# A gated layer, two attention fronts and the return path of a mixture of experts, restaged

**Profiler page.** One profiled execution on the slowest core, in us unless ns is written; L12 is line 12 of the kernel. 1 busy time (PEld: TensorE's weight loads), 2 busy tenths in 40 slices (PEclk: granted clock), 3 DMA queues, 4 the chain that ended last, 5 costly groups with the idle time before them and its releaser, 6 DMA issues. The chain is left out here.

```text
span 2721.1 us, 27760 instructions
## 1 busy us (share of the span) xinstructions
PE 2032.7 (75%) x7846; PEld 1094.0 (40%) x7870; DVE 1375.3 (51%) x2147; ACT 1171.1 (43%) x2797; POOL 608.3 (22%) x464
## 2 busy tenths in 40 slices
PE   5683997985798868786871899934366989987576
PEld 3251443432333434343441466612133555554255
DVE  4356112015444289627752000047876888887534
ACT  3562222143333348424740111114556777876323
POOL 1010000002000142133214000050004988881000
PEclk8896998997898989898995899955656999997787
DMA  2000000000000100000003222130003210200100
GB/s 90 0 0 0 0 31 0 0 16 31 0 0 16 62 1 1 16 0 0 1 1 117 77 93 93 47 94 0 0 3 62 62 33 30 62 1 1 64 16 32
DMA packets 28495, 78.62 MB, mean 29 GB/s; under 512 B 3551, under 2 KB 14312, under 8 KB 24696
## 3 DMA queue, kind: packets, MB, share of 16 engines
q1 hardware_dynamic: 20520, 62.94, 7.1%
q0 software_dynamic: 3072, 8.39, 1.1%
q10 hardware_dynamic: 4802, 6.02, 0.7%
HBM read 62.45 MB, written 14.89 MB: 28 GB/s over the span
## 5 line engine op out<-in xcount | busy, mean ns | idle before, releaser
L1837 PE MATMUL banks<-dbl,consts 128*128 128x512 f32 x512 | 242.6, 597 | 2.1 <-ACT a L1888 1.2
L1089 ACT ACTIVATE hid<-banks,neg 128x128 f32<-128x128 f32 x512 | 180.2, 380 | 140.2 <-DVE neg L1113 121.4
L1937 DVE TENSOR_TENSOR_SCAN hid<-banks,hid 128x1024 f32<-128x1024 f32 x86 | 196.5, 2285 | 20.6 <-ACT banks L1871 15.1
L1881 ACT ACTIVATE dbl<-banks,dbn 128x256 f32<-128x256 f32 x384 | 154.9, 478 | 83.7 <-PE banks L1828 83.7
L183 POOL TENSOR_TENSOR x<-h 128x512 f32<-128x512 f32 x32 | 39.5, 1266 | 621.4 <-POOLq L63 421.2
L1828 PE MATMUL banks<-consts,hid 128*128 128x128 f32 x688 | 100.0, 281 | 41.0 <-DVE hid L1937 23.4
L175 PE MATMUL banks<-hid,consts 128*128 128x512 f32 x240 | 113.6, 629 | 17.5 <-ACT hid L193 17.5
L187 ACT ACT_TABLE_LOAD x15 | 19.2, 1283 | 241.6 <-PEq L63 241.6
L313 PE MATMUL banks<-x,weights 128*128 x256 | 115.0, 608 | 10.4 <-ACTq L325 5.6
L1828 PEld LDWEIGHTS banks<-consts,hid 128*128 128x128 f32 x688 | 81.0, 143 | 94.7 <-DVE hid L1937 52.2
L1379 PE MATMUL banks<-w,hid 128*128 128x256 f32 x512 | 119.1, 386 | 0.0
(11 more groups left out here) (418 smaller groups left out, 4294.0 us busy)
## 6 DMA issues: line engine op xcount, KB each, us to landing
w<-in_moe SPq DMA_DIRECT2D x16, 1024.0 KB
x<-b_rows SPq DMA_DIRECT2D x32, 256.0 KB, 3.2
weights<-in_L_ffn SPq DMA_DIRECT2D x1, 4104.0 KB, 12.6
weights<-in_L_ffn SPq DMA_DIRECT2D x2, 2048.0 KB, 7.7
rows_in<-c SPq DMA_DIRECT2D x2, 2048.0 KB, 9.5
c<-rows_in SPq DMA_DIRECT2D x8, 512.0 KB, 8.9
rows_out<-d ACTq DMA_DIRECT2D x8, 512.0 KB, 9.6
scale<-b_rows SPq DMA_DIRECT2D x16, 256.0 KB, 3.2
```

The source lines that it names most:

```text
L1089: ins = nc.scalar.activation(e[:, c, h * N:(h + 1) * N], src[:, h], ACT.Exp, bias=neg[:, c, h:h + 1], accum_out=tot[:, c, h:h + 1])
L1837: mm = nc.tensor.matmul(yT[a], k.const("ident"), zT[i % 2][:, 2 * a:2 * a + 2].rearrange("p b m -> p (b m)"), start=n == 0, stop=n == ST - 1)
L1881: ins = nc.scalar.activation(zT[i % 2][:, b], hT[u][:, t * C:(t + 1) * C], ACT.Copy, scale=dbn[:, g * BG + b, ST + n:ST + n + 1])
L1937: v.tensor_tensor_scan(fold(h), fold(dA[i % 2]), fold(h), 0.0, ALU.mult, ALU.add).then_inc(s["scanned"], 1)
```

**Timings so far.**

| engine or transfer | busy us (share of the span) or time to landing |
|---|---|
| TensorE matmul (PE) | 2032.7 (75%) |
| VectorE (DVE) | 1375.3 (51%) |
| ScalarE (ACT) | 1171.1 (43%) |
| GpSimd (POOL) | 608.3 (22%) |
| one load of 4104 KB of weights | 12.6 us from issue to landing |
| rows of one expert, 512 KB, into HBM | 9.6 us from issue to landing |

**Computes.**

```python
h = h + _L1_attn_ref(_layernorm(h), ...)   # q, k, v = x @ Wqkv + b; q, k scaled to unit length over the channels
                                           # s = sum over the tokens of a sample of k * v; out = (q * s) @ Wout + b
h = h + _L1_ffn_ref(_layernorm(h), ...)
h = h + _L2_attn_ref(_layernorm(h), ...)   # 16 heads: q, k, v; rotary turn of q and k; softmax; times Wu, + bu
h = h + _L2_ffn_ref(_layernorm(h), ...)
# L2_ffn: layernorm with gain and bias; qkv; rotary turn; causal softmax; Wproj; layernorm; then
gates = jax.nn.softmax(flat @ Wgate)
_, top_inds = jax.lax.top_k(gates, 2)      # 8 experts, 512 places each, in order of the tokens
exp_in = jnp.zeros((E, capacity, d)).at[e_flat, p_eff].set(flat[t_flat], mode='drop')
hmid = jax.nn.gelu(exp_in @ W1 + b1)       # 256 -> 1024
exp_out = hmid @ W2 + b2                   # 1024 -> 256
moe = jnp.zeros((N, d)).at[t_flat].add(exp_out[e_flat, p_g] * gate[:, None])
```

**Patch.** The gated layer becomes one stage: in step t the engines normalise group t, make q, k and v of group t-1, and gate and write out group t-2. Each attention front becomes one stage of the same kind (`attention_front`): normalisation, products, value rows and rotary turn of different groups in one step; that of the second takes in the last product of the rotary attention (`enter`) and two normalisations. The weights of both attention layers are loaded at the start of the first front. The loops of these stages and of the experts are written out.

The rows scattered to the experts carry four more numbers: the token's place, its two gates and its first expert. In the experts' stage VectorE works out from them the gate and the destination of each row, multiplies the results by the gate, and GpSimd scatters them, four indirect transfers per expert, to a table in HBM ordered by choice and token, cleared beforehand. `combine` reads that table with four plain transfers, adds the two halves, turns and adds to `h`.

```diff
+class Norm:
...
+    def pair(self, pool, j, src, dst):
+        self.nc.gpsimd.tensor_tensor(dst[:, 0], src[:, 0], src[:, 1], ALU.add).then_inc(self.s["paired"], 1)
+    def mean(self, pe, j, dst):
+        pe.wait_ge(self.s["paired"], j + 1)
+        if j:
+            pe.wait_ge(self.s["centred"], CC * j)
+        self.nc.tensor.matmul(self.mean_bank, self.k.const("avg"), dst[:, 0], start=True, stop=True).then_inc(self.s["mean_ready"], 1)
+    def centre(self, dve, j, src, dst):
+        dve.wait_ge(self.s["mean_ready"], j + 1)
+        for c in range(CC):
+            self.nc.vector.tensor_tensor(dst[:, c], src[:, c], self.mean_bank, ALU.subtract).then_inc(self.s["centred"], 1)
+    def square(self, act, j, dst):
+        for c in range(CC):
+            act.wait_ge(self.s["centred"], CC * j + c + 1)
+            self.nc.scalar.activation(self.squares(j)[:, c], dst[:, c], ACT.Square).then_inc(self.s["squared"], 1)
+    def var(self, pe, j):
+        if j:
+            pe.wait_ge(self.s["log_ready"], j)
+        for c in range(CC):
+            pe.wait_ge(self.s["squared"], CC * j + c + 1)
+            mm = self.nc.tensor.matmul(self.var_bank, self.k.const("avg"), self.squares(j)[:, c], start=c == 0, stop=c == CC - 1)
+        mm.then_inc(self.s["var_ready"], 1)
+    def root(self, act, j):
+        scale = self.k.scale[:, j % 4]
+        act.wait_ge(self.s["var_ready"], j + 1)
+        self.nc.scalar.activation(scale, self.var_bank, ACT.Ln, bias=self.k.eps(self.eps)).then_inc(self.s["log_ready"], 1)
+        act.wait_ge(self.s["log_ready"], j + 1)
+        self.nc.scalar.activation(scale, scale, ACT.Exp, scale=-0.5).then_inc(self.s["scale_ready"], 1)
+    def scale(self, dve, j, dst, gain=None, bias=None):
+        dve.wait_ge(self.s["scale_ready"], j + 1)
+        dve.wait_ge(self.s["centred"], CC * (j + 1))
+        first, self.done = self.done, self.done + CC * (1 if bias is None else 2)
+        for c in range(CC):
+            self.nc.vector.scalar_tensor_tensor(dst[:, c], dst[:, c], gain[:, c:c + 1] if gain is not None else 1.0,
+                                                self.k.scale[:, j % 4], ALU.mult, ALU.mult).then_inc(self.s["normed"], 1)
+        if bias is not None:
+            for c in range(CC):
+                dve.wait_ge(self.s["normed"], first + c + 1)
+                self.nc.vector.tensor_scalar(dst[:, c], dst[:, c], bias[:, c:c + 1], None, ALU.add).then_inc(self.s["normed"], 1)
...
+                for t in range(NG + 2):
+                    if t < NG:
+                        norm.mean(pe, t, at(x, t))
+                    if 1 <= t <= NG:
+                        if t == 1:
+                            pe.wait_ge(s["weights_in"], 16)
+                        pe.wait_ge(s["normed"], CC * t)
+                        for m in range(4):
+                            product(t - 1, m)
+                    if t < NG:
+                        norm.var(pe, t)
+                    if 1 <= t <= NG:
+                        product(t - 1, 4), product(t - 1, 5)
+                        lengths(t - 1)
+                    if t >= 2:
+                        out(t - 2)
...
+                nc.scalar.preload_act_table_set("natural_log_exp_and_others")
+                for t in range(NG + 1):
+                    if t < NG:
+                        norm.square(act, t, at(x, t))
+                    if t >= 1:
+                        for m in range(4):
+                            take(t - 1, m, "qk_taken")
+                    if t < NG:
+                        norm.root(act, t)
+                    if t >= 1:
+                        squares(t - 1, 0), squares(t - 1, 1)
+                        take(t - 1, 4, "v_taken"), take(t - 1, 5, "v_taken")
+                        root(t - 1, 0), root(t - 1, 1)
...
+                def gate(g):
+                    scaled(g, 0, "q_scaled"), scaled(g, 1, "k_scaled")
+                    dve.wait_ge(s["k_scaled"], g + 1)
+                    dve.wait_ge(s["v_taken"], 2 * g + 2)
+                    nc.vector.tensor_tensor(at(v, g), at(kk, g), at(v, g), ALU.mult).then_inc(s["kv_done"], 1)
+                    dve.wait_ge(s["kv_done"], g + 1)
+                    nc.vector.tensor_reduce(total[:, g].rearrange("p c b -> p (c b)"), at(v, g).rearrange("p c (b n) -> p c b n", n=N), AX.X, ALU.add).then_inc(s["total_ready"], 1)
...
+                for t in range(NG + 2):
+                    if t < NG:
+                        norm.centre(dve, t, at(h, t), at(x, t))
+                    if t >= 2:
+                        gate(t - 2)
+                    if t < NG:
+                        norm.scale(dve, t, at(x, t))
+                    if t >= 2:
+                        add(t - 2)
             @s.block.gpsimd
             def _(pool):
...
+                for t in range(NG + 2):
+                    if t < NG:
+                        norm.pair(pool, t, at(h, t), at(x, t))
+                    if t >= 2:
+                        pool.wait_ge(s["total_ready"], t - 1)
+                        for m in range(CC):
+                            own = by_sample(at(q, t - 2)[:, m])
+                            nc.gpsimd.tensor_tensor(own, own, total[:, t - 2, m].unsqueeze(2).to_broadcast([P, BG, N]), ALU.mult).then_inc(s["q_done"], 1)
...
+def attention_front(k, norms, heads_of, values, q, kk, vn, cos, sin, swap, coming, awaited=None, clear=None, enter=None):
...
+    L, E = len(norms), 0 if enter is None else 1
+    LAG = E + L
...
+                def partner(g, i):
+                    n = g * 4 + i
+                    x, c = parts[i]
+                    pe.wait_ge(s["taken"], g * 6 + i + 1)
+                    if n >= 2:
+                        pe.wait_ge(s["sin_done"], n - 1)
+                    nc.tensor.matmul(swapped[n % 2], swap, at(x, g)[:, c], start=True, stop=True).then_inc(s["partner_ready"], 1)
...
+                for t in range(LAG + NG):
+                    g, own = t - LAG, steps[t]
+                    work, entering = 0 <= g < NG, E and t < NG
+                    if t == LAG and coming:
+                        pe.wait_ge(s["weights_in"], 16 * len(coming))
+                    if own:
+                        norm.mean(pe, own[0], at(jobs[own[0]][2], jobs[own[0]][0]))
+                    if work:
+                        pe.wait_ge(s["normed"], NORMED[max(j for j in range(len(jobs)) if jobs[j][0] == g) + 1])
+                        product(g, 0), product(g, 1)
+                    if entering:
+                        into(t, 0)
+                    if len(own) > 1:
+                        norm.mean(pe, own[1], at(jobs[own[1]][2], jobs[own[1]][0]))
+                    if work:
+                        product(g, 2), product(g, 3)
+                    if own:
+                        norm.var(pe, own[0])
+                    if work:
+                        value(g, 0), partner(g, 0), partner(g, 1)
+                    if len(own) > 1:
+                        norm.var(pe, own[1])
+                    if work:
+                        value(g, 1), partner(g, 2), partner(g, 3)
+                    if entering:
+                        into(t, 1)
...
+                for t in range(LAG + NG + 1):
+                    g, own = t - LAG, steps[t]
+                    if own:
+                        centre(own[0])
+                    if E and t < NG:
+                        entered(t, 0)
+                    if len(own) > 1:
+                        centre(own[1])
+                    if 0 <= g - 1 < NG:
+                        add(g - 1, 0), add(g - 1, 1), add(g - 1, 2), add(g - 1, 3)
+                    if own:
+                        scale(own[0])
+                    if 0 <= g < NG:
+                        sine(g, 0), sine(g, 1)
+                    if len(own) > 1:
+                        scale(own[1])
+                    if 0 <= g < NG:
+                        sine(g, 2), sine(g, 3)
+                    if E and t < NG:
+                        entered(t, 1)
...
+                def cosine(g, i):
+                    x, c = parts[i]
+                    pool.wait_ge(s["partner_ready"], g * 4 + i + 1)
+                    d = by_sample(at(x, g)[:, c])
+                    nc.gpsimd.tensor_tensor(d, d, per_token(cos[:, c]), ALU.mult).then_inc(s["cos_done"], 1)
...
+                for t in range(LAG + NG + 1):
+                    g = t - LAG
+                    for j in steps[t]:
+                        pair(j)
+                    if t < NG:
+                        blank(t)
+                    if 0 <= g < NG:
+                        cosine(g, 0), cosine(g, 1), cosine(g, 2), cosine(g, 3)
...
-    layernorm(k, h, x)
+    coming, k.coming = k.coming, None
     with ExitStack() as ctx:
         vn = k.sb(ctx, "vn", [P, B, CC, HPC, 32])
-        for name, dst, times in (("q", q, HD ** -0.5), ("k", kk, 1.0)):
```

(230 more changed lines are left out.)

368 lines of the change are left out of this document (231 added, 137 removed).

**Forecast.** The prediction took TensorE's list to bound each merged stage and the experts, with all stretches serial. Savings of 27 (gated layer) + 16 and 22 (fronts) + 30 (return path) = 95 us gave about 2634 us, range 2598 to 2672.

**After the run.** Faster: a run takes 2.5% less time than it did.

The changed kernel took 2657.41 us (median of four runs, 2654.36 to 2664.1) against 2729.74: a ratio of 0.975, 95% interval 0.9729 to 0.977. It is faster by 72 us; 95 were forecast, and the time lies in the forecast range. Between the two profiled executions the span fell by 68.5 us, from 2721.1 to 2652.6, and the mean granted clock rose from 0.864 to 0.873.

The account below looks back on a forecast made before the run.

Parts of the forecast that it names:

- The gated layer: Gated layer merged into one stage: TensorE's list bounds it, 98 us against 125.6, saving 27 us.
- The fronts: Merged attention fronts, bound by TensorE's list: first 84 us, saving 16; second 117 against 135, saving 22 with two stage changes.
- my 84: First front: 67 us of products, 9 to fill, 8 for the last rotary turn.
- The strongest way to the other side: Merged stages: TensorE waits each step for VectorE's roughly 9 us, giving back 135 to 150: about 2770 us; slower 0.04.
- The return path: After the experts: gathers (40 us) and store (9.6) go; last scatters (about 6) and plain reads come; about 30 us saved.
- my 12.6: Return path: 4 MB of plain reads take about as long as the 4104 KB weight load, 12.6 us.

**Why the prediction was right in direction and 23 us short.**

The main cause of the gain: stages that ran one behind another now share one TensorE list, and the gathers are gone. With only the gated layer put back the kernel took 2686.0 us, with only the old return path 2681.6, with only both old fronts 2669.7, against 2657.4 for the change and 2729.7 before. Put back singly, the three cost 0.0107, 0.0089 and 0.0048 of the time of before, together 0.0244 of the 0.025 gained.

- **The gated layer: right.** I took 92 products, 81 us, plus 17 to fill and to empty the pipeline, 98 us in all; it took 99.0, of which TensorE was busy for 84.6, and without a pause from 566 to 620 us at a granted clock of 1.00. The sums that GpSimd makes for its normalisations cost no pause in these steps: it makes the first three at the start.
- **The fronts: the step that failed.** I said that TensorE's list bounds each merged stage, and counted 84 us for the first front and 113 for the second with its output product (117 by its terms, less 4 for two stage changes). They took 90.4 and 126.2. The list did not bound them: at the head of a step TensorE makes the mean of a normalisation, and it waited there for a sum of two channel chunks that GpSimd made only behind work of the step before, 9.9 us in the first front and 16.3 us in the second. Behind each long pause its products ran slower. In the first front the sum stood behind GpSimd's cosine products; with it moved ahead of them, and nothing else changed, that front took 79.2 us and the kernel 2647.5. Two pauses of 2.98 us and 5.0 us in the slower records behind them make up 11.0 of the 11.2 us that this front gained. In the second, four of the five sums waited for VectorE to add the last result of the output product to `h`, and that product came last in TensorE's step; the fifth stood behind cosine products. With two products of q moved ahead of the mean, that front took 114.8 us, of which TensorE was busy for 93.9 (I had counted 92), and the kernel 2639.1 with the first front at 85.9.
- **Some luck in the first front.** With its pauses gone it took 79.2 us, under my 84: I had put some 5 us too much on filling and ending it, and that hid part of what the pauses cost.
- The Trainium skill (TensorE: Matmul & The Clock Gate, section "Architectural detail: the array is 16× 32×32, not 1× 128×128") calls GpSimd's queue strictly first in, first out, for each of the engine's cores. The trace agrees: in the first front the sum starts at 877.22 us, as the cosine run that began at 874.77 and lasted 2.48 us ends.
- **The strongest way to the other side, as I put it,** was that the fixed order makes TensorE wait in each step for VectorE's 9 us, 135 to 150 us in all. The fixed order did make TensorE wait, but for GpSimd's sums, at 2 to 4 us a pause, and not in the gated layer's full steps: 26 us of waits in the fronts, of which 3.9 in the first and 5.2 in the second fell in steps that only fill the pipeline.
- **The return path: right in kind, its terms partly off.** Forecast 30 us, measured 26.4 with the experts. The 32 gathers are gone, as I said. The store before them cost 5.3 us (1770.29 to 1775.58 in the kernel before), not 9.6. After, the reads are issued 7.1 us behind the last results (1722.5 to 1729.6), where I had 6 for the last scatters and their landing. The four plain reads land 7.1 to 12.4 us behind their issue, so my 12.6 holds for all of them; VectorE adds the first halves from 8.2 us on. I left out what follows: from the addition that begins as the last read lands (1742.41), turning and adding to `h` take 7.2 us until the next layer begins at 1749.58. Before, 5.5 us passed from the issue of the last gather to the next layer.

The timeline of the kernel after, first the head of one step of the second front (L1265 is the output product, L1356 VectorE's adding of it to `h`, L252 GpSimd's sum, L258 the mean, L1240 products of q and k), then from the last expert's results to the next layer:

```profile
1124.90 1.88 PE L1265 MATMUL banks<-d,weights 128*128 128x512 f32 x4
...
1129.20 1.26 POOL L252 TENSOR_TENSOR x<-h 128x512 f32<-128x512 f32 x1 [2.22 <-DVE h L1356]
...
1130.51 1.43 PE L258 MATMUL banks<-x,consts 128*128 128x512 f32 x2 [3.74 <-POOL x L252]
...
1131.74 5.03 PE L1240 MATMUL banks<-a,weights 128*128 128x512 f32 x8
...
1721.61 0.88 DVE L1865 TENSOR_SCALAR d<-banks,gate 128x256 f32<-128x256 f32 x2 [7.67 <-PE banks L1810]
...
1729.55 0.81 SPq L1898 DMA_DIRECT2D b<-rows_back  x2
...
1737.78 2.36 DVE L1911 TENSOR_TENSOR b<-b,c 128x1024 f32<-128x1024 f32 x2 [15.29 <-DMA c<-rows_back]
...
1742.41 1.23 DVE L1911 TENSOR_TENSOR b<-b,c 128x1024 f32<-128x1024 f32 x1
...
1749.58 0.33 SPq L161 DMA_DIRECT2D weights<-in_L_attn  x1
```

What stays open: with GpSimd's sum moved in the first front and TensorE's products moved in the second, the kernel took 2639.6 us and not the 2635 I expected. In that run the second front took 121.2 us, 6.4 more than with TensorE's products moved alone, and TensorE was busy 6.4 us longer in it. Eight product records took 5.40 us behind each of two pauses of 2.0 and 2.3 us, at a granted clock of 0.68; with the products moved alone they took 3.70 us behind the same pauses, at 1.00. Why the clock fell in one and not in the other was not settled.

**What to carry to other kernels.**

When stages are merged into steps on shared engines, TensorE's total bounds the stage only if nothing at the head of its step depends on what another engine does last in the step before. Look through every engine's list for such a dependence; moving one instruction per step of GpSimd ahead of four others was worth 11 us in one front here. Count also the work that stands behind the last transfer: here 7.2 us that my sum did not have.

**What the runs showed of the hardware.**

Pauses of 3 us cost TensorE more than their length. In the first front the mean behind such a pause took 2.02 and 2.07 us, with no pause 1.02: the lower of its two levels, 1.2 instead of 2.4 GHz. The sixteen product records behind it took 7.88 and 9.15 us instead of 7.03, and the granted clock of the two steps was 0.92 and 0.84, where the same steps without a pause had 1.00. The Trainium skill (TensorE: Matmul & The Clock Gate, section "What's actually happening") says that a monitor sets the clock between these two levels by how busy the array has been of late; these rows agree. Pauses of 2.0, 2.2 and 2.3 us in the second front lowered it in one execution and not in another (eight product records in 5.40 us at 0.68, and in 3.70 us at 1.00).
